# A four-layer transformer kernel whose stage loops are written out turn by turn

## The chip, the core and the metric

The kernel runs on one core of a Trainium2 chip. The core has five engines, each with an instruction stream and a sequencer of its own: TensorE (PE in the profile, its weight loads PEld), VectorE (DVE), ScalarE (ACT), GpSimd (POOL) and SyncE (SP), which here only issues DMAs. The engines meet through semaphores: an instruction adds to one when it is done, and another engine's sequencer waits until it has reached a value. The metric is the device time of one execution in microseconds (us).

## What is computed

Sixteen batches of 256 tokens of width 128 pass four layers. Each layer is an attention and a feed-forward part behind a layer norm with a shift and a scale that depend on the batch, and each result is gated and added to the tokens:

```python
x = L0_attn_x                                  # (16, 256, 128)
mod = (_silu(L0_c) @ L0_wmod).reshape(L0_c.shape[0], 6, 1, -1)
sa, ca, ga, sb, cb, gb = (mod[:, 0], mod[:, 1], mod[:, 2], mod[:, 3], mod[:, 4], mod[:, 5])
...
h = _layernorm(x, axis=-1) * (1 + ca) + sa
x = x + ga * _L0_attn_ref(h, L0_attn_W_attn, L0_attn_W_proj)
h = _layernorm(x, axis=-1) * (1 + cb) + sb
x = x + gb * _L0_ffn_ref(h, ...)
...                                            # layers 1, 2, 3 in the same form
```

Layer 0 has 64 heads of width 8 with a causal mask and a mixture of 8 experts; layer 1 has 16 heads of width 64 and a feed-forward part quantized to FP4 levels; layer 2 has one head of width 128, and as its feed-forward part a small two-layer transformer with windowed attention and a gelu part in each; layer 3 has 16 heads of width 8 without a mask and an expert layer with keys and values.

## The kernel before

The work stands in eleven stages, one after the other: small-head attention (layer 0, class `PairAttention`), experts (`ExpertsFfn`), head-pair attention (layer 1, `HeadPairAttention`), levels (`LevelsFfn`), size attention (layer 2, `SizeAttention`), window attention and gelu part (`WindowAttention`, `GatedMlp`), the same two once more, small-head attention (layer 3, again `PairAttention`), keys (`KeysFfn`). Between two stages all engines meet, and POOL clears the semaphores.

Within a stage the batches are pipelined in software. A turn of the stage works on several batches at once: on batch `first` with the first part of its steps, on batch `first - 1` with the second, and so on to a depth of 3 or 4. The order of the steps in a turn is a list written out by hand, the same for all engines, and each engine's function (`tensor`, `scalar`, `vector`, in most stages `gpsimd`, in the small-head stages `sync`) walks the list and emits its own share. Hand-overs of PSUM banks go through `Ring` and `Share`: `fill` and `take` wait until a semaphore has reached a value that counts all uses so far. `Chain.link` lets VectorE wait for one of its own results in the same way.

`all_turns` (line 320) drives this. The first `depth` turns are written out one by one. Then comes a hardware loop (`Fori`) of each engine, with 2 turns in its body (3 in the small-head stages), and the rest of the turns is written out again. Depth 3 with 2 turns in the body gives 6 passes (turns 3 to 14); depth 4 gives 6 passes of 2 or 4 passes of 3 (turns 4 to 15). A pass ends with a branch back to the start of the body (line 325), in the last pass not taken; each engine has a loop and a branch of its own and meets no other engine there. In the eleven stages each engine that is looped passes 62 times, and takes the branch back 51 times.

A `Turn` knows whether it stands in the loop: `more` is the loop's register expression there and `None` in a turn that is written out. What depends on the number of the batch (a semaphore value, the place of a batch in a tensor) is then `more * factor + plus`, which the engine's sequencer has to work out with register instructions before it can wait or issue; in a turn that is written out it is a constant. In four stages (both small-head ones, head pairs, levels) POOL has a loop of its own over 16 batches, `pool.Fori(0, BATCH)`.

Every turn with the first part live starts on VectorE with a layer norm, of which POOL computes one small power (line 246). So POOL's line 246 ticks once per turn for the first sixteen turns of such a stage, and the distance of two ticks is the length of a turn.

## Time and profile before

| | |
|---|---|
| three runs | 4205.17, 4214.51, 4213.86 us; median 4213.86 us |
| the profiled execution | 4209.13 us, of which the trace's span is 4207.3 us |
| busy in the span | PE 3462.6 us (82%), DVE 3057.0 us (73%), ACT 2147.7 us (51%), POOL 381.0 us (9%) |
| granted TensorE clock, mean | 0.909 |

Times in the trace count from the start of the span. "Busy" leaves out what a sequencer does alone: waits, register instructions, branches. The stages lie at these times:

| stage | from, to (us) | PE busy (us) | DVE busy (us) |
|---|---|---|---|
| small heads, layer 0 | 23 to 1081 | 932 | 752 |
| experts | 1081 to 1485 | 376 | 368 |
| head pairs | 1485 to 2192 | 647 | 426 |
| levels | 2192 to 2450 | 121 | 194 |
| sizes | 2450 to 2630 | 112 | 125 |
| window, first | 2630 to 2985 | 316 | 289 |
| gelu, first | 2985 to 3101 | 88 | 71 |
| window, second | 3101 to 3467 | 318 | 292 |
| gelu, second | 3467 to 3597 | 94 | 82 |
| small heads, layer 3 | 3597 to 4052 | 342 | 337 |
| keys | 4052 to 4207 | 107 | 109 |

### The profile page before, as it was taken

What the parts mean: (1) busy time and instruction counts of PE and PEld (TensorE: products, weight loads), DVE (VectorE), ACT (ScalarE), POOL (GpSimd) and SP (SyncE); (2) the same over time, 40 slices, a digit from 0 to 9 for tenths busy, and PEclk for the clock granted to TensorE, in tenths of its full rate; (3) what the DMA queues carried; (4) which work ended last, traced back from release to release, by engine and by line L of the source; (5) the groups of instructions that cost most, each with busy time, mean ns of one, the idle gap of its engine ahead of it and who ended that gap; (6) DMA issues with size and microseconds to landing.
All of it is one profiled execution on the core that took longest, in us unless ns stands there. A gap on an engine that the chain in (4) does not pass through costs nothing. (4 is left out here: it accounts for less than half of the span.)

```text
span 4207.3 us, 98481 instructions
## 1 busy us (share of the span) xinstructions
PE 3462.6 (82%) x35845; PEld 2418.0 (57%) x35845; DVE 3057.0 (73%) x7163; ACT 2147.7 (51%) x4384; POOL 381.0 (9%) x340
## 2 busy tenths in 40 slices
PE   5899899899899979999974556899779987677776
PEld 3555555555688857676753344566556656444444
DVE  4777777776699956666667767888568876777766
ACT  2566666666577734444443333677337761344431
POOL 1000000000000000000000001333023210100000
PEclk6899999999899979999997777999999998788888
DMA  3000000000100000000000000000000000000000
GB/s 103 3 4 4 4 5 4 5 4 4 37 1 0 0 36 2 2 2 2 2 15 0 0 24 15 1 0 0 14 6 1 0 1 3 17 3 3 3 2 20
DMA packets 30838, 36.64 MB, mean 9 GB/s; under 512 B 14456, under 2 KB 24720, under 8 KB 29200
## 3 DMA queue, kind: packets, MB, share of 16 engines
q1 hardware_dynamic: 30480, 31.55, 2.4%
q8 instruction: 264, 4.33, 0.4%
q14 instruction: 94, 0.77, 0.1%
HBM read 27.39 MB, written 2.18 MB: 7 GB/s over the span
## 5 line engine op out<-in xcount | busy, mean ns | idle before, releaser
L1020 DVE TENSOR_REDUCE a_row_max<-a_to_dve_bank 128x4 f32<-128x1024 f32 (+1 forms) x512 | 625.4, 1221 | 156.1 <-PE a_to_dve_bank L809 140.2
L911 ACT ACTIVATE res_arena<-a_to_act_bank 128x1024 f32<-128x1024 f32 x384 | 385.6, 1024 | 265.8 <-PE a_to_act_bank L809 130.8
L827 PE MATMUL a_to_dve_bank<-a_kT,a_qT 64*128 64x256 bf16 (+1 forms) x2560 | 217.1, 268 | 62.0 <-DVE a_row_max L1020 55.4
L3158 ACT ACTIVATE w_probs<-w_scores_bank,w_shift,w_inverse 128x128 f32<-128x128 f32 x512 | 190.9, 480 | 132.4 <-DVE w_shift L3269 132.1
L1660 ACT ACTIVATE a_probs<-a_scores_bank,a_shift 128x256 f32<-128x256 f32 (+1 forms) x512 | 210.9, 451 | 91.1 <-DVE a_shift L1717 89.5
L865 PE MATMUL a_outs<-res_arena,a_v 128*32 128x128 f32 x6144 | 251.5, 290 | 1.2 <-ACT a_featured L920 0.9
L1670 ACT COPY a_probsT<-a_turned_bank 128x512 f32<-128x512 f32 x192 | 116.4, 606 | 246.1 <-PE a_turned_bank L1584 246.0
L3186 POOL TENSOR_TENSOR w_inverse<-w_total,w_power 128x16 f32<-128x16 f32 x64 | 184.4, 2899 | 440.9 <-DVE w_total L3232 440.9
L846 PE MATMUL a_to_act_bank<-a_qT,a_kT 64*128 64x128 bf16 (+1 forms) x1792 | 207.8, 311 | 16.5 <-issue 11.3
L865 PEld LDWEIGHTS a_outs<-res_arena,a_v 128*32 128x32 f32 x6144 | 155.6, 114 | 83.0 <-issue 59.1
L902 ACT COPY a_qT<-a_to_act_bank 128x2048 bf16<-128x2048 bf16 (+1 forms) x96 | 151.6, 1580 | 61.9 <-PE a_to_act_bank L757 61.9
L827 PEld LDWEIGHTS a_to_dve_bank<-a_kT,a_qT 64*128 64x128 bf16 x2560 | 83.9, 97 | 164.9 <-DVE a_row_max L1020 106.2
L911 ACT ACTIVATE a_probs<-a_to_act_bank 128x1024 f32<-128x1024 f32 x128 | 131.1, 1024 | 76.7 <-PE a_to_act_bank L809 37.2
L1699 DVE TENSOR_TENSOR a_qk<-a_proj_bank,res_arena 128x512 f32<-128x512 f32 x128 | 88.4, 690 | 97.6 <-PE a_proj_bank L1560 97.4
L246 POOL TENSOR_TENSOR a_rstd<-a_var,a_power 128x2 f32<-128x2 f32 x64 | 44.7, 698 | 1260.3 <-DVE a_var L220 1260.3
L809 PE MATMUL a_to_dve_bank<-res_paired 64*128 64x256 bf16 (+2 forms) x1536 | 154.6, 281 | 0.0
L1560 PE MATMUL a_proj_bank<-a_hT,res_arena 128*128 128x256 f32 x512 | 145.9, 410 | 6.7 <-DVE a_qk L1699 5.5
L2775 ACT ACTIVATE f_up_raw<-f_ups_bank,f_b_up 128x256 f32<-128x256 f32 x256 | 109.2, 491 | 79.3 <-PE f_ups_bank L2729 79.3
L920 ACT COPY a_featured<-a_outs 128x512 f32<-128x512 f32 x160 | 93.9, 587 | 108.8 <-PE a_outs L865 108.8
L1715 DVE TENSOR_REDUCE a_row_max<-a_scores_bank 128x4 f32<-128x1024 f32 (+1 forms) x96 | 117.2, 1221 | 38.9 <-PE a_scores_bank L1627 38.1
L890 ACT CAST a_packed_q<-a_misc_bank 128x1536 bf16<-128x1536 f32 (+1 forms) x64 | 61.3, 958 | 164.8 <-PE a_misc_bank L735 164.6
L2738 PE MATMUL f_downs_bank<-res_arena,f_hidden 128*128 128x128 f32 x1024 | 137.0, 279 | 10.1 <-DVE f_hidden L2874 10.1
(399 smaller groups left out, 8711.0 us busy)
## 6 DMA issues: line engine op xcount, KB each, us to landing
res_gate<-gates SPq DMA_DIRECT2D x8, 1024.0 KB, 7.7
a_qT<-a_maxT SPq DMA_DIRECT2D x192, 8.0 KB
a_qT<-a_maxT SPq DMA_DIRECT2D x192, 2.0 KB
res_arena<-in_L_gate_up SPq DMA_DIRECT2D x1, 2048.0 KB
res_arena<-mod_rows SPq DMA_DIRECT2D x1, 2048.0 KB, 9.0
out<-res_x SPq DMA_DIRECT2D x1, 2048.0 KB, 8.7
cst_wmod<-in_L_wmod SPq DMA_DIRECT2D x4, 384.0 KB, 4.4
res_arena<-in_L_w SPq DMA_DIRECT2D x1, 1536.0 KB, 6.3
```

Of the source, the lines that this page charges most:

```text
L809: mm = pe.matmul(out, self.res["half_ident"][r, n, :], self.res["half_masks"][r, 2 * which + n:2 * which + n + 1, cols].broadcast_to([64, ...
L827: mm = pe.matmul(bank[:, c:c + w], self.qT[slot][r, row + u, qt * P:(qt + 1) * P], self.kT[slot][r, (row + u) // a.sets, 0:w], start=(u == ...
L846: mm = pe.matmul(out, self.kT[slot][r, head, keys], self.qT[slot][r, 4 * c + u:4 * c + u + units, queries], start=(u == 0), stop=True, ski ...
L865: mm = pe.matmul(self.outs[32 * u:32 * u + 32, col:col + P], self.v[slot][:, kb, 2 * head + half, :], self.probs[n % 4][:, half, u * P:(u ...
L902: to_act.emptied(self.nc.scalar.copy(self.qT[turn.slot(k, 3)][:, self.pack_rows * m:self.pack_rows * (m + 1), t * P:(t + 1) * P], bank[:, ...
L911: to_act.emptied(self.nc.scalar.activation(self.probs[exps % 4][:, :, :].rearrange("p a q -> p (a q)"), bank[:, :], ACT.Exp, scale=self.a. ...
L1020: to_dve.emptied(dve.tensor_reduce(self.row_max[:, qt, :, row:row + units], bank[:, :].rearrange("p (a u k) -> p a u k", a=2, u=units), AX ...
L1560: mm = pe.matmul(bank[:, i * TOK:(i + 1) * TOK], self.w[:, n * P:(n + 1) * P], self.hT[:, :], start=(i == 0), stop=True, skip_group_check= ...
L1660: ins = self.nc.scalar.activation(self.probs[n % 2][:, c, i * w:(i + 1) * w], bank[:, c * 512 + i * w:c * 512 + (i + 1) * w], ACT.Exp, bia ...
L2738: mm = pe.matmul(bank[:, t * P:(t + 1) * P], self.hidden[e % self.DEEP][:, c, t * P:(t + 1) * P], self.w_down[:, e * C + c, :], start=(t = ...
L3158: ins = self.nc.scalar.activation(self.probs[t][:, c, g, :], scored[:, at_bank:at_bank + P], ACT.Exp, bias=self.shift[:, t, c, g:g + 1], s ...
L3186: pool.tensor_tensor(self.inverse[slot][:, t, :, :].rearrange("p c h -> p (c h)"), self.total[slot][:, t, :, :].rearrange("p c h -> p (c h ...
```

## The change

`UNROLL` becomes `None` in all eight stage classes, and `all_turns` then writes out every turn with `more = None`. No step is moved on any engine; the order of the steps, the banks and the buffers stay as they are. POOL's own loops over 16 batches in four stages stay.

```diff
 def all_turns(eng, depth, unroll, go):
 
+
+    if unroll is None:
+        for first in range(BATCH + depth - 1):
+            go(Turn(first, None, depth))
+        return
     passes = (BATCH - depth) // unroll
     for first in range(depth):
         go(Turn(first, None, depth))
...
-    DEPTH, UNROLL = 4, 3
+    DEPTH, UNROLL = 4, None
...
-    DEPTH, UNROLL = 3, 2
+    DEPTH, UNROLL = 3, None
```

The last two edits stand for eight of the kind, one in each class. Lines behind `all_turns` move down by 5.

TensorE at the end of the loop's body in the head-pair stage, before. Line 325 is the loop, line 352 the wait for a free bank, ISA and REGISTER_ALU are register instructions; `a_outs_bank` takes the values of the heads, `a_scores_bank` the scores of the next turn:

```order
L1580 REGISTER_ALU
L1584 MATMUL a_turned_bank<-res_ident,a_probs 128x128 x4
L1596 REGISTER_ALU
L352 REGISTER_ALU
L1600 MATMUL a_misc_bank<-res_ident,a_heads_out 128x128 x4
L1639 MATMUL a_outs_bank<-a_v,a_probsT 64x64 x16
L325 REGISTER_ALU
L325 COMPARE_AND_BRANCH
```

The same place in the changed kernel, with the first instructions of the next turn behind it:

```order
L1589 MATMUL a_turned_bank<-res_ident,a_probs 128x128 x4
L1605 MATMUL a_misc_bank<-res_ident,a_heads_out 128x128 x4
L1644 MATMUL a_outs_bank<-a_v,a_probsT 64x64 x16
L1627 MATMUL a_scores_bank<-res_masks,res_identb 128x512 x2
L1632 MATMUL a_scores_bank<-a_qk 128x128 x8
```

The matmuls stand in the same order; the branch and the register instructions are gone.

VectorE at the end of the loop's body in the size stage, before (lines 1999 to 2622 finish a batch, 2009 scales and shifts the next norm):

```order
L1999 TENSOR_TENSOR a_scratch<-a_outs_bank,res_arena 128x256
L2620 ISA
L2620 TENSOR_TENSOR a_scratch<-a_scratch,res_gate 128x256
L40 ISA
L2622 ISA
L2622 TENSOR_TENSOR res_x<-res_x,a_scratch 128x256
L40 REGISTER_ALU
L225 TENSOR_SCALAR a_next_xhat<-res_x,a_next_mv,a_next_rstd 128x128 x2
L1978 TENSOR_TENSOR a_v<-a_fronts_bank,res_arena 128x256
L1991 RECIPROCAL a_inverse<-a_total 128x2
L40 REGISTER_ALU
L1992 TENSOR_TENSOR a_mixed<-a_outs_bank,a_inverse 128x256
```

The same place in the changed kernel:

```order
L2004 TENSOR_TENSOR a_scratch<-a_outs_bank,res_arena 128x256
L2625 TENSOR_TENSOR a_scratch<-a_scratch,res_gate 128x256
L2627 TENSOR_TENSOR res_x<-res_x,a_scratch 128x256
L225 TENSOR_SCALAR a_next_xhat<-res_x,a_next_mv,a_next_rstd 128x128 x2
L1983 TENSOR_TENSOR a_v<-a_fronts_bank,res_arena 128x256
L1996 RECIPROCAL a_inverse<-a_total 128x2
L1997 TENSOR_TENSOR a_mixed<-a_outs_bank,a_inverse 128x256
```

The register instructions between dependent vector instructions are gone, and with them those of lines 2009 and 325 that follow in the rows before.

## Rows read from the trace of the kernel before

**Rows 1.** The page: busy us, instructions; instruction queue: packets, MB, share of 16 engines.
```profile
PE 3462.6 (82%) x35845; PEld 2418.0 (57%) x35845; DVE 3057.0 (73%) x7163; ACT 2147.7 (51%) x4384; POOL 381.0 (9%) x340
...
q8 instruction: 264, 4.33, 0.4%
```

**Rows 2.** Line 325, PE, ns min/median/max: small heads 0, head pairs, small heads 3, window.
```profile
L325 PEldq COMPARE_BRANCH  x3: 3824/3892/4307, 423.1 to 798.3; - x3
...
L325 PEldq COMPARE_BRANCH  x5: 3934/4086/4173, 1688.2 to 2029.3; - x5
...
L325 PEldq COMPARE_BRANCH  x3: 3360/3615/3674, 3766.3 to 3929.5; - x3
...
L325 PEldq COMPARE_BRANCH  x6: 76/208/218, 2732.7 to 2941.5; - x6
```

**Rows 3.** Timeline of PE around the first branch back of the head-pair stage.
```profile
1687.68 1.15 PE L1639 MATMUL a_outs_bank<-a_v,a_probsT 128*64 128x64 f32 x32
1692.55 0.60 PE L1622 MATMUL a_scores_bank<-res_masks,res_identb 128*128 128x512 bf16 x2 [3.72 <-issue]
```

**Rows 4.** Windows, small heads 0, head pairs, small heads 3: first pass, then the others.
```profile
core 0: us, PE busy (x) PEld busy (x) DVE busy (x) ACT busy (x) POOL busy (x), PEclk, DMA share, GB/s
238.50:423.10 184.60, 170.27 (x2628) 105.29 (x2626) 140.47 (x237) 120.54 (x120) 9.03 (x9) 0.97 0.02 4
423.10:985.60 562.50, 512.16 (x7870) 317.64 (x7870) 422.34 (x711) 361.40 (x360) 27.10 (x27) 0.97 0.02 4
...
1607.70:1688.20 80.50, 77.42 (x823) 58.74 (x820) 53.17 (x111) 39.48 (x152) 1.39 (x2) 1.00 0.01 2
1688.20:2113.00 424.80, 396.07 (x4068) 298.60 (x4066) 265.78 (x551) 197.77 (x760) 6.95 (x10) 0.97 0.01 2
...
3688.00:3766.30 78.30, 60.82 (x848) 36.97 (x847) 62.24 (x159) 37.49 (x49) 4.64 (x9) 0.87 0.01 3
3766.30:4011.70 245.40, 192.38 (x2541) 116.55 (x2542) 187.73 (x478) 112.83 (x145) 13.92 (x27) 0.81 0.01 3
```

**Rows 5.** Windows, head pairs: turn 2 (written out), and a loop turn without a branch.
```profile
1570.38:1610.62 40.24, 38.71 (x408) 29.34 (x408) 26.41 (x56) 19.74 (x76) 0.69 (x1) 1.00 0.01 2
1735.50:1775.71 40.21, 36.52 (x386) 28.05 (x386) 26.44 (x55) 19.74 (x76) 0.69 (x1) 1.00 0.01 2
```

**Rows 6.** Windows, sizes: turn 3 (written out), one loop turn, all twelve loop turns.
```profile
2479.09:2487.21 8.12, 5.46 (x33) 4.00 (x33) 7.47 (x31) 3.38 (x11) 1.46 (x2) 1.00 0.00 0
...
2554.60:2563.68 9.08, 5.43 (x34) 4.14 (x34) 7.57 (x32) 3.84 (x12) 1.39 (x2) 1.00 0.00 0
...
2487.00:2603.20 116.20, 79.43 (x399) 61.29 (x398) 91.58 (x361) 45.42 (x133) 16.70 (x24) 0.87 0.00 0
```

**Rows 7.** Timeline of DVE in sizes: line 2620 in a written-out turn, in the loop.
```profile
2474.26 0.41 DVE L1999 TENSOR_TENSOR a_scratch<-a_outs_bank,res_arena 128x256 f32<-128x256 f32 x1
2474.71 0.43 DVE L2620 TENSOR_TENSOR a_scratch<-a_scratch,res_gate 128x256 f32<-128x256 f32 x1
...
2550.74 0.43 DVE L2620 TENSOR_TENSOR a_scratch<-a_scratch,res_gate 128x256 f32<-128x256 f32 x1 [0.16 <-DVE a_scratch L1999]
```

**Rows 8.** Windows, turn 2 (written out), then turns 3 to 14: experts, keys, second gelu, levels.
```profile
1124.64:1148.59 23.95, 23.23 (x142) 20.61 (x141) 22.82 (x74) 17.10 (x42) 0.82 (x2) 1.00 0.01 1
1148.59:1438.41 289.82, 278.72 (x1682) 247.20 (x1681) 275.40 (x877) 206.31 (x494) 11.00 (x13) 1.00 0.00 0
...
4073.60:4081.83 8.23, 6.67 (x47) 5.28 (x45) 6.75 (x32) 1.37 (x3) 0.69 (x2) 1.00 0.00 0
4081.83:4183.45 101.62, 78.50 (x402) 55.09 (x403) 81.42 (x373) 16.41 (x36) 8.35 (x13) 0.87 0.00 0
...
3487.23:3494.01 6.78, 5.29 (x29) 4.18 (x28) 5.01 (x19) 1.42 (x3) 0.69 (x1) 0.90 0.00 0
3494.01:3585.27 91.26, 68.53 (x392) 55.82 (x392) 61.06 (x217) 16.99 (x36) 8.35 (x13) 0.95 0.00 0
...
2228.98:2243.66 14.68, 7.76 (x30) 5.44 (x29) 11.45 (x30) 4.79 (x11) 0.73 (x1) 0.73 0.00 1
2243.66:2418.47 174.81, 87.16 (x337) 61.97 (x336) 138.27 (x349) 57.48 (x120) 9.58 (x13) 0.73 0.00 0
```

More of the change, by code:

```diff
@@ L1779 @@
 class SizeAttention:
-    DEPTH, UNROLL = 4, 2
+    DEPTH, UNROLL = 4, None
     BLOCKS = QT * (QT + 1) // 2
@@ L2112 @@
 class LevelsFfn:
-    DEPTH, UNROLL, I = 3, 2, 352
+    DEPTH, UNROLL, I = 3, None, 352
     def __init__(self, s, nc, res, w):
@@ L2345 @@
 class KeysFfn:
-    DEPTH, UNROLL = 3, 2
+    DEPTH, UNROLL = 3, None
     E, ES, K = 16, 32, 4
@@ L2625 @@
 class ExpertsFfn:
-    DEPTH, UNROLL = 3, 2
+    DEPTH, UNROLL = 3, None
     E, C, K = 8, 2, 2
@@ L2938 @@
 class WindowAttention:
-    DEPTH, UNROLL = 4, 2
+    DEPTH, UNROLL = 4, None
     HEADS, PAIRS, HD = 8, 4, 64
@@ L3326 @@
 class GatedMlp:
-    DEPTH, UNROLL = 3, 2
+    DEPTH, UNROLL = 3, None
     HID, H = 341, D // 2
```

## The prediction, made before the change was run

> **What bounds the kernel now.** I first read the table by stage: in most stages TensorE is the busiest engine or level with VectorE, and no stage waits for memory. So I asked what a loop costs, and where. The view by source line answers that for line 325, the loop's branch. On PE's sequencer the branch back takes 3.8 to 4.3 us in the first small-head stage (3 times), 3.9 to 4.2 us in the head-pair stage (5 times) and 3.4 to 3.7 us in the second small-head stage (3 times); in the window stage, whose body is shorter, the median is 0.208 us [rows 2]. In the other stages it is as short as there. The long ones are not hidden. In the timeline PE ends its values at 1688.83 and starts the next score matmul at 1692.55, idle for 3.72 us, and the releaser column says "issue": no semaphore was awaited [rows 3]. The instruction stream itself was late. That the instruction queue q8, with packets of 16 KB (4.33 MB in 264), moves during the whole span [rows 1] fits a sequencer that fetches code and has to fetch it again after such a branch.
>
> The second cost of a loop is register work. Where a value depends on the batch, the sequencer computes it before the wait or the instruction can go. This shows where an engine's instructions are short and follow from each other: in a written-out turn of the size stage line 2620 starts 0.04 us after line 1999 has ended (2474.26 + 0.41, then 2474.71); in the loop the same pair has a gap of 0.16 us [rows 7].
>
> What makes this case easy to price is that the kernel before holds both kinds of turn. The last turn ahead of each loop has all parts live and is written out; it does in full what a loop turn does. So each term below is a length of loop turns minus a length of the same turns without the cost.
>
> **The change, part by part.**
>
> The long branches go. In these three stages the first pass of the loop has no branch back in its length, and the others have one each [rows 4]. First small-head stage: three passes in 562.5 us against 3 x 184.6 = 553.8, so 8.7 us. Head pairs: five passes in 424.8 against 5 x 80.5 = 402.5, so 22.3 us. Second small-head stage: three in 245.4 against 3 x 78.3 = 234.9, so 10.5 us. Sum 41.5 us. The branches themselves sum to about 12.0, 20.3 and 10.6 us [rows 2]. The first stage wins back a part, since the other engines run ahead while PE stands. Head pairs pay more than the branch: the granted clock of the first pass is 1.00 and of the five others 0.97 [rows 4], so after each stall PE runs a while at the lower level, 1.2 GHz instead of 2.4. Both effects are already in the differences. DVE's and ACT's branches of the first stage lie inside PE's stall and cost nothing of their own; without PE's they go too.
>
> Here a rule bears on the sum. The Trainium skill (Runtime: NRT & Kernel Launch, section Instruction fetch mechanics) says that a taken branch to code that isn't on the chip costs a fetch, and that PE's instruction memory holds 2048 instructions. The head-pair body is some 1740 instructions (1624 matmuls and loads, and register work) and would fit by that figure, as would that of the second small-head stage; by it 22.3 + 10.5 us would not be there to gain. The rows show stalls in both, and the rows decide; that a long body stalls and a short one doesn't agrees with the rule.
>
> The rest of those three stages: in head pairs a written-out turn takes 40.24 us and a loop turn without branch 40.21 [rows 5]: no gain from register work, because PE is busy over 90% and its sequencer runs ahead. I take nothing there. For the two small-head stages I take the same reasoning and allow 2 us together over 24 loop turns.
>
> Sizes: this is the stage with the largest register cost. All twelve loop turns take 116.2 us, 9.68 each; the written-out turn 3 takes 8.12 [rows 6]. The difference, 1.56 x 12 = 18.8 us, is an upper end, since turn 3 had clock 1.00 and the twelve 0.87. A loop turn at clock 1.00 takes 9.08 [rows 6], so 0.96 x 12 = 11.5 us is due to the loop at equal clock. VectorE is busy 7.47 us of the 8.12, so it can't go much below. But in turn 3 the other engines may have been ahead, which a steady state doesn't give for nothing. The lower end is the gap of line 2620, 0.12 us [rows 7], some three times per turn: 4 us. I take 9, nearer to the matched turn.
>
> Second gelu stage: turn 2 takes 6.78, the twelve others 91.26 / 12 = 7.61 [rows 8]. That would be 9.9 us. A part of the twelve are turns with a dip of the clock, which stay; I take half, 5 us. Experts: 23.95 against 24.15, 2.4 us. Keys: 8.23 against 8.47, 2.9 us. Levels: 14.68 against 14.57, nothing (clock 0.73 in both) [rows 8]. First gelu stage: I take 1, as an estimate from the second's 5 with PE less often waiting. The two window stages: PE is the bound, and the most they can give is six short branches each, 12 x 0.208 = 2.5 us [rows 2]; I take 1.
>
> Sum: 41.5 + 2 + 9 + 5 + 2.4 + 2.9 + 1 + 1 = 64.8, say 65 us. The profiled execution took 4209.1 us, and 4209.1 - 65 = 4144. It lies 4.7 us below the median of the three runs, 4213.9, which is within their spread of 9 us; against the median the forecast is 4149 us, and I give that.
>
> What the change adds: code that has to be fetched once for each turn, instead of staying on the chip for the passes of a short loop. In the first small-head stage this is so already, as the body of 3 turns is fetched anew in each pass, at PE's full pace, and the time between branches is as long as the written-out turns'. In the short stages the written-out turn 2 is fetched fresh and is not longer than the loop turns [rows 8, 6], apart from 0.11 us in levels. So I take nothing. The waits for the gates, which VectorE now does in each turn of the first stage, are met long before; 24 of them at some 0.1 us each lie behind PE. POOL's own loops stay and are short.
>
> **The rivals.**
>
> *Only the long branches count.* The register work elsewhere hides behind other engines, and what VectorE gains it waits for PE or ACT. For: in head pairs exactly this is seen [rows 5]. Against: three stages show shorter written-out turns [rows 6, 8]. Time: 4213.9 - 41.5 = 4172, with a few us either way 4163 to 4184.
>
> *More than the matched turns show.* The 12-turn differences hold in full: 18.8 for sizes and 9.9 for gelu in place of 9 and 5, 4 more in the first gelu stage and keys, and a clock that dips less often as PE's work stands denser: 15 to 30 us more. Time 4119 to 4134.
>
> *Slower: the fetch becomes the bound.* Eight stages now run their loops from code that stays on the chip, and would fetch every turn. The twelve loop turns of experts, sizes, keys, levels and a gelu stage hold 3363, 797, 805, 673 and 784 matmuls and loads [rows 6, 8]; with the other gelu stage and some 4,000 in each window stage (an estimate from PE's 316 busy us there) it is about 15,000 of PE's 71,690. The 264 packets serve at most those 71,690 and some passes twice, so 270 instructions each [rows 1], which makes some 55 more packets. If each stalled PE as a branch does now, 3.9 us, they would cost 215 us, and the time would be 4214 - 65 + 215 = 4364. It decides from 65 / 55 = 1.2 us for each packet, where the gain is eaten up. Against: PE fetches in the first stage at the densest pace of all without an idle gap. For: VectorE and ScalarE have a smaller store, and their stages with many short instructions were never fetched for long.
>
> *The change does less than it says*: the branches go but the stall stays, because it comes from the length of the code and not from the branch. Then 4214. The passes without a branch show no such stall, so this is unlikely.
>
> **How the numbers follow.** The forecast (4135 to 4163) has 0.50. Only the long branches (4163 to 4184) 0.22. More than the matched turns (under 4135) 0.17. Something between that and no change, 4184 to 4201, 0.04. No change 0.03. Slower 0.04. About 0.3%, 13 us, is what a measurement of this kernel tells from no change. So faster 0.93, within 0.3% 0.03, slower 0.04. The range 4120 to 4184 leaves out the slow cases and the outer half of the better one.
>
> **What would show it.** In the changed kernel's trace PE has no idle gap of over 3 us with "issue" in the three attention stages; the head-pair stage is 22 us shorter and its ticks of POOL's line 246 are 40.2 us apart throughout, with the clock at 1.00; the small-head stages are 9 to 10 us shorter each. The size stage's turns are 8.3 to 9.2 us long, line 2620 follows line 1999 (then 2625 and 2004) within 0.04 us everywhere. Queue q8 has clearly more than 264 packets. The prediction is wrong if gaps with "issue" turn up at the rate of those packets, above all in experts and keys, or if turns in the short stages are as long as before.

## The result: 113 us less, where 65 were forecast

The changed kernel took 4099.65 us (median of 4 executions, 4088.61 to 4106.04); beside it the kernel before took 4212.55 (4205.17 to 4214.51). The ratio is 0.9732, with a 95% interval of 0.9707 to 0.9758. The forecast was 4149, its range 4120 to 4184. So the sign and the main mechanism held, and the size was too small by nearly half. The profiled execution of the changed kernel took 4106.04 us with a span of 4104.2, 103.1 less than the span before. The tables below account for those 103. Times are medians of the executions at the usual granted clock; one execution of `act_loops` had 0.632 and took 4996.26 us, and is left out.

The page of the changed kernel: totals by engine and the instruction queues, to be read against [rows 1].

```profile
span 4104.2 us, 89655 instructions
...
PE 3413.5 (83%) x35845; PEld 2394.4 (58%) x35845; DVE 3046.9 (74%) x7163; ACT 2149.4 (52%) x4384; POOL 380.8 (9%) x340
...
q8 instruction: 288, 4.72, 0.5%
q14 instruction: 121, 0.98, 0.1%
```

The engines execute the same number of operations as before. PE's busy time is 49 us less, because its matmuls meet the higher clock more often (the mean granted clock of the span is 0.925), and VectorE's is 10 us less; the other 54 us of the 103 are time in which PE stood idle.

Queue q8 has 24 packets more. That isn't a miscount of the third rival, which had 55: it is the sum of two movements. The run `attn_only` below, which writes out the three attention stages alone, has

```profile
q8 instruction: 233, 3.82, 0.4%
```

so these stages take 31 fewer packets than in the kernel before (264), which fits long bodies that were fetched again in each pass, and the eight other stages take 55 more, the rival's number. With PE alone written out (`pe_only`) q8 has 288 packets too, so it is PE's queue. The second instruction queue, q14, went from 94 to 121. What failed in that rival was the price: 55 packets at 3.9 us each. PE's trace has no idle gap of over 0.15 us with "issue" behind it.

Windows by stage of the changed kernel: small heads 0, experts, head pairs, levels, sizes, first gelu, second gelu, small heads 3, keys.

```profile
core 0: us, PE busy (x) PEld busy (x) DVE busy (x) ACT busy (x) POOL busy (x), PEclk, DMA share, GB/s
25.60:1068.20 1042.60, 922.62 (x13984) 571.63 (x13984) 752.58 (x1271) 642.41 (x640) 57.37 (x56) 0.96 0.03 9
1068.20:1470.10 401.90, 376.08 (x2240) 332.01 (x2240) 366.99 (x1174) 276.62 (x657) 12.80 (x16) 0.98 0.03 10
1470.10:2155.40 685.30, 639.52 (x6496) 477.02 (x6496) 423.96 (x882) 317.47 (x1217) 11.15 (x16) 0.97 0.02 7
2155.40:2404.40 249.00, 115.53 (x457) 82.27 (x457) 193.28 (x487) 81.58 (x167) 11.66 (x16) 0.71 0.02 6
2404.40:2562.40 158.00, 104.18 (x528) 79.37 (x528) 120.16 (x484) 60.84 (x177) 22.45 (x32) 0.83 0.05 16
2927.80:3040.10 112.30, 86.22 (x512) 72.59 (x512) 69.92 (x260) 24.00 (x49) 11.15 (x16) 0.94 0.04 13
3406.00:3524.50 118.50, 89.15 (x512) 71.44 (x512) 81.62 (x292) 23.99 (x49) 11.15 (x16) 0.94 0.01 4
3524.50:3962.30 437.80, 329.65 (x4512) 203.06 (x4512) 336.61 (x855) 203.06 (x257) 28.79 (x56) 0.83 0.02 6
3962.30:4094.80 132.50, 100.45 (x544) 70.27 (x544) 107.27 (x499) 21.93 (x48) 11.15 (x16) 0.90 0.00 1
```

The same stages, cut in the same way in both traces (at the semaphore with which VectorE enters each stage), in us; the last two columns are the forecast term and what was gained. "Written, registers kept" is the experiment `registers` below, which splits the gain into branches (before minus it) and register work (it minus after):

| stage | before | written, registers kept | after | forecast | gained |
|---|---|---|---|---|---|
| small heads 0 | 1060.0 | 1045.2 | 1042.6 | 9.7 | 17.4 |
| experts | 404.0 | 403.8 | 401.8 | 2.4 | 2.2 |
| head pairs | 706.8 | 685.3 | 685.4 | 22.3 | 21.4 |
| levels | 259.3 | 257.3 | 249.0 | 0 | 10.3 |
| sizes | 168.5 | 168.9 | 158.0 | 9 | 10.5 |
| first gelu | 115.5 | 114.9 | 112.3 | 1 | 3.2 |
| second gelu | 129.3 | 128.8 | 118.5 | 5 | 10.8 |
| small heads 3 | 456.4 | 445.8 | 437.9 | 11.5 | 18.5 |
| keys | 142.5 | 143.8 | 132.4 | 2.9 | 10.1 |
| two window stages | 731.8 | 731.5 | 731.3 | 1 | 0.5 |

The stages' gains sum to 104.9 us; the changed kernel enters the first of them 1.7 us later. A stage isn't measured to the tenth by one profile. Small heads 0 took 1034 to 1048 us in the twelve profiles in which neither PE nor VectorE looped there; head pairs without PE's branch stayed within 684.0 to 687.5, levels with the changed kernel's code took 246.2 to 249.8, small heads 3 436.6 to 440.8, sizes 155.4 to 158.1, and the two window stages 724.9 to 733.1 over all runs, so their 0.5 us is nothing.

The stall at the end of a pass is gone. PE's timeline of the changed kernel at the place in the head-pair stage that [rows 3] shows of before:

```profile
start us, us, engine line op out<-in xcount [idle before <-releaser]
...
1669.17 1.15 PE L1644 MATMUL a_outs_bank<-a_v,a_probsT 128*64 128x64 f32 x32
1670.26 0.60 PE L1627 MATMUL a_scores_bank<-res_masks,res_identb 128*128 128x512 bf16 x2
```

The score matmul starts before the last value matmul has ended, in place of 3.72 us of standing with "issue" behind it. And the gated addition of the size stage, VectorE's timeline of the changed kernel (lines 2004 and 2625 are 1999 and 2620 of before, [rows 7]):

```profile
2546.78 0.42 DVE L2004 TENSOR_TENSOR a_scratch<-a_outs_bank,res_arena 128x256 f32<-128x256 f32 x1
2547.23 0.42 DVE L2625 TENSOR_TENSOR a_scratch<-a_scratch,res_gate 128x256 f32<-128x256 f32 x1
2547.69 0.43 DVE L2627 TENSOR_TENSOR res_x<-res_x,a_scratch 128x256 f32<-128x256 f32 x1
```

The second starts 0.45 us after the first, which lasts 0.42: 0.03 us between them, in a turn that stood in the loop before (there 0.16).

### The profile page after: what moved, and what is told of

Read it like the earlier page. It is cut to its first block and busy times, and to the rows that moved or that the text cites. A ratio compares the mean times of both kernels' runs of the same rounds, so it can differ in the third digit from the quotient of the medians.

```text
span 4104.2 us, 89655 instructions
## 1 busy us (share of the span) xinstructions
PE 3413.5 (83%) x35845; PEld 2394.4 (58%) x35845; DVE 3046.9 (74%) x7163; ACT 2149.4 (52%) x4384; POOL 380.8 (9%) x340
## 5 line engine op out<-in xcount | busy, mean ns | idle before, releaser
L916 ACT ACTIVATE res_arena<-a_to_act_bank 128x1024 f32<-128x1024 f32 x384 | 384.7, 1024 | 228.5 <-PE a_to_act_bank L814 112.0
L832 PEld LDWEIGHTS a_to_dve_bank<-a_kT,a_qT 64*128 64x128 bf16 x2560 | 81.6, 96 | 168.9 <-DVE a_row_max L1025 100.5
L2743 PE MATMUL f_downs_bank<-res_arena,f_hidden 128*128 128x128 f32 x1024 | 137.0, 279 | 10.8 <-DVE f_hidden L2879 10.8
L3030 PE MATMUL w_proj_bank<-res_arena,w_hT 128*128 128x512 f32 x256 | 138.2, 650 | 8.7 <-DVE w_hT L2940 8.7
```

Of the source, the lines that this page charges most:

```text
L832: mm = pe.matmul(bank[:, c:c + w], self.qT[slot][r, row + u, qt * P:(qt + 1) * P], self.kT[slot][r, (row + u) // a.sets, 0:w], start=(u == ...
L916: to_act.emptied(self.nc.scalar.activation(self.probs[exps % 4][:, :, :].rearrange("p a q -> p (a q)"), bank[:, :], ACT.Exp, scale=self.a. ...
L3030: proj.filled(pe.matmul(bank[:, :], self.hT[slot][:, self.SPANS[t]], self.w[:, c * self.INNER:(c + 1) * self.INNER], start=True, stop=True))
```

## Experiments

### Which part: one engine, one group of stages

**pe_only, dve_only.** The written-out form on PE alone, and on VectorE alone; the other engines keep their loops. The edit, for `pe_only` at eight places:

```diff
-            all_turns(pe, at.DEPTH, at.UNROLL, lambda turn: at.tensor(pe, turn))
+            all_turns(pe, at.DEPTH, None, lambda turn: at.tensor(pe, turn))
```

> Only TensorE's turns are written out; VectorE, ScalarE, GpSimd and SyncE keep their loops. Theory A (VectorE's register work is what lengthens the short stages): the three attention stages gain some 42 to 50 us, since only PE's branches were late, the short ones next to nothing; 4162 to 4172 us. Rival C (PE's register work leaves PE idle, and so lets its clock drop): levels 249, second gelu 118, keys 132 us as in the changed kernel; 4095 to 4115 us.

> Only VectorE's turns are written out. Theory A: the long branches on PE stay (11 of 3.4 to 4.3 us), and the short stages gain what the changed kernel gains there, some 40 us: 4165 to 4180 us. Rival C (PE's register work counts): below 10 us gained, 4200 to 4212 us.

Measured: `pe_only` 4172.31 us, ratio 0.9905 [0.9889, 0.9922]; `dve_only` 4153.98 us, 0.9865 [0.9848, 0.9881]. With PE alone the head pairs fall from 706.8 to 687.0 and small heads 3 from 456.4 to 443.3, but small heads 0 stays at 1059.0, and the short stages stay too (levels 258.4, sizes 168.6, second gelu 128.4, keys 142.1). With VectorE alone it is the other way round: levels 246.6, keys 133.7, second gelu 119.8, sizes 163.7, while small heads 0 and head pairs stay (1058.3, 708.9) and small heads 3 loses 6.9 us (449.5). So most of what the short stages gain, they gain on VectorE. Sizes is the exception, with 4.8 of its 10.5 us; with ScalarE alone looped (`act_loops` below) it took 161.8 in place of 158.0, so a part of the rest is ScalarE's. `dve_only` gained 55 us, more than was expected of it (4165 to 4180), since small heads 3 and, within their spread, the windows came on top of the short stages.

**attn_only.** The written-out form on all engines, for the two kinds of attention that have long bodies.

```diff
-    DEPTH, UNROLL = 4, 3
+    DEPTH, UNROLL = 4, None
...
-    DEPTH, UNROLL = 3, 2
+    DEPTH, UNROLL = 3, None
```

> Both small-head stages and the head-pair stage are written out on all engines, the eight other stages keep their loops. If the stages add up without effect on each other: 57 us less, as the traces give it by stage (17 + 21 + 19), so 4155 us. If a part of what the trace of the changed kernel shows in these stages is the luck of the clock's phase, only the 41.5 us that I had worked out: 4171 us.

Measured: 4150.49 us, 0.986 [0.9844, 0.9877]. 1037.5, 685.3 and 438.9 us for the three attention stages, the others as before (levels 258.1, keys 143.0).

### Branch or register work

**one_pass.** Meant to keep the register work and to take the branches back away, by one pass over all the turns.

```diff
-    with eng.Fori(0, passes) as n:
-        for u in range(unroll):
+    with eng.Fori(0, 1) as n:
+        for u in range(passes * unroll):
```

> Every loop is made a loop of one pass that holds all its turns: no branch goes back any more, but each turn still has its values and addresses worked out in registers. Theory A (in the attention stages the branch is the cost, in the short stages the register work is): small heads 0, head pairs and small heads 3 become 9 to 17, 21 and 10 to 18 us shorter, levels, sizes, gelu and keys keep their 259, 168, 129 and 142 us; 4160 to 4172 us in all. Rival B (the branch back is the cost everywhere, also where it takes 0.2 us): as fast as the changed kernel, 4095 to 4110 us, with levels at 249, second gelu at 118 and keys at 132 us.

Measured: 4106.12 us, 0.9752 [0.9736, 0.9768], and 89755 instructions. The compiler folded the single pass: the 3302 plain register instructions of VectorE are 11 here. So this is the changed kernel over again, and tells nothing between the two causes. It serves as a repetition: each stage is within 2 us of the changed kernel's.

**registers.** All turns written out, but the turn's number comes from a register that the compiler can't foresee.

```diff
-    with eng.Fori(0, passes) as n:
+    count = eng.alloc_register()
+    eng.reg_mov(count, 1)
+    with eng.Fori(0, 2):
+        eng.reg_alu(count, count, 1, ALU.logical_shift_right)
+    for p in range(passes):
+        n = eng.snap(count, min_val=0, max_val=passes - 1)
         for u in range(unroll):
             go(Turn(depth + u, n * unroll, depth))
+        eng.reg_add(count, count, 1)
```

> All turns written out on all engines, so that no branch goes back, but the number of the pass stands in a register that the compiler can't see through: each turn works out its waits and addresses in registers as in the kernel before. Theory A (register work is the cost in the short stages): levels 259, sizes 168, second gelu 129, keys 142 us as before, and the attention stages as in the changed kernel (1043, 685, 438 us); 4150 to 4160 us in all. Rival B (the branch back, also the short one, is the cost everywhere): levels 249, sizes 158, second gelu 118, keys 132; 4100 to 4110 us.

Measured: 4167.76 us, 0.9903 [0.9887, 0.992]. From 4209.66 before, that is 42 us for the branches, and 68 from there to the changed kernel for the register work. The second number carries the distance between sessions, as `one_pass`, which is the changed kernel over again, took 4106.12 and not 4099.65; by the stage table, from single profiles, it is 49 and 56. The total lies above the 4150 to 4160 expected, mostly because small heads 3 keeps 7.9 us of register work. The stage table shows where each sits: the branches in the three attention stages (14.8, 21.5 and 10.6 us), the register work in levels, sizes, keys, second gelu and small heads 3 (8 to 11 each). In head pairs register work costs nothing, as the prediction had it.

**six.** Six turns in the body, two passes, in each stage.

```diff
-    DEPTH, UNROLL = 4, 3
+    DEPTH, UNROLL = 4, 6
```

> The loops stay, with 6 turns in the body and 2 passes: one branch back in each stage in place of 3 or 5, all register work kept. Theory A: short stages as before (levels 259, sizes 168, second gelu 129, keys 142 us), the attention stages lose all long branches but one each: 4162 to 4175 us. Rival B: the short stages get four fifths of the changed kernel's gain, levels 251, sizes 160, second gelu 120, keys 134: 4115 to 4130 us.

Measured: 4170.8 us, 0.9914 [0.9898, 0.9931]. PE's branches back, line 325, over the whole kernel:

```profile
L325 PEldq COMPARE_BRANCH  x22: 76/151/4133, 608.7 to 4140.8; - x22
```

There are 11 loops and two passes each; six branches to the start of a body are 3.70 to 4.13 us long, in the three attention stages and now also in experts and in both windows, whose bodies are three times as long as before. Experts took 407.4, 3 us more than before; of the windows the second took 369.8 (3 more) and the first 363.1 (2 less), which is within their spread. Fewer branches, but more of the bodies are long. Second gelu and keys took 125.7 and 137.4, less than the 129 and 142 expected under theory A: with 6 turns in the body VectorE has 790 fused register instructions in place of 1024, so the run didn't keep all register work.

### Which register work

In VectorE's stream of before there are two sorts of register instructions: 3302 plain ones, which mostly compute the value that a wait compares with, and 1024 fused ones, which mostly compute a tile's address. The next runs put back one sort, on VectorE alone, into the changed kernel.

**reg_waits.** Wait values from a register, addresses constant.

```diff
+            if depth <= first < BATCH:
+                n, at = eng.snap(count, min_val=0, max_val=BATCH - 1), first - depth
+                eng.wait_ge = lambda sem, value: wait_ge(sem, n + (value - at))
             go(Turn(first, None, depth))
```

> The changed kernel, all turns written out, but on VectorE every wait of the turns that stood in the loops compares with a value that is computed in a register from the turn's number; tile addresses stay constants, the other engines are untouched. Some 3,570 register instructions come back on VectorE (the kernel before had 3,302). Theory 'a register instruction costs its own time': the instruction after it starts later by the 0.05 us or more that it takes, since VectorE's instructions wait for each other; VectorE's short stages then lose what they had won by VectorE alone: levels some 257 us long, keys 142, second gelu 128, sizes 163; in all 4135 to 4150 us. Theory 'the register-held wait value costs' gives the same here. Theory 'it is the addresses in registers': no loss, 4095 to 4108 us.

**spare_shifts.** Waits and addresses constant, one idle register instruction ahead of each wait.

```diff
+        def after_a_shift(sem, value):
+            eng.reg_alu(count, count, 1, ALU.logical_shift_right)
+            met[:] = sem, value
+            wait_ge(sem, value)
```

> The changed kernel, but on VectorE one register shift, whose result the following wait does not use, stands ahead of each wait in the same turns; the waits compare with constants, addresses are constants. Some 4,460 register instructions on VectorE. Theory 'a register instruction costs its own time': a loss a little above that of the kernel with computed wait values, by the ratio of the counts: 4145 to 4165 us, levels 257 to 260 us. Theory 'the register-held wait value costs' (the sum is cheap, but the wait can't be set up before it is known): nearly no loss, 4098 to 4110 us, levels 249 to 251 us.

**reg_addresses.** Addresses from a register, wait values constant.

```diff
+def ds(n, size, step=None):
+    step = step or size
+    if NOW:
+        count, at = NOW
+        n = count * step + (n - at * step)
+    return bass.ds(n, size)
```

> The changed kernel, but on VectorE every tile address that depends on the batch is computed in a register from the turn's number, in the turns that stood in the loops; the waits compare with constants, the other engines are untouched. 794 fused register instructions come back (the kernel before had some 1,040 on VectorE), and 61 plain ones. Theory 'the address costs, the wait value doesn't': a fused register instruction stands between a wait and the instruction that uses the address, and starts only when the wait has ended; the step from one gated addition to the next is 0.60 us again in place of 0.46. Second gelu 124 to 129 us, levels 254 to 258, keys 138 to 143, in all 4128 to 4150 us. Rival 'only wait values and addresses together cost, through the sequencer's sum of work': short stages within 2 us of the changed kernel's, 4100 to 4115 us.

Measured: `reg_waits` 4120.0 us, 0.9792 [0.9777, 0.9807]; `spare_shifts` 4127.33, 0.9816 [0.9801, 0.9831]; `reg_addresses` 4138.43, 0.984 [0.9823, 0.9856]. Over the changed kernel's 4099.65 that is 20, 28 and 39 us. Their traces have 3821, 5503 and 61 plain instructions on VectorE and 153, 160 and 805 fused ones (the expectations counted lower for the first two). The profiled executions lie 10, 21 and 30 us above that of the changed kernel, in the same order, so the sizes are good to about 10 us; by both counts 805 fused ones cost at least twice what 3821 plain ones do. VectorE's timeline of `reg_waits`, then of `reg_addresses`, at the same three operations of the second gelu stage (only the line numbers differ):

```profile
3468.24 0.42 DVE L3506 TENSOR_TENSOR g_scratch<-g_outs_bank,res_arena 128x256 f32<-128x256 f32 x1
3468.70 0.42 DVE L2641 TENSOR_TENSOR g_scratch<-g_scratch,res_gate 128x256 f32<-128x256 f32 x1
3469.16 0.42 DVE L2643 TENSOR_TENSOR res_x<-res_x,g_scratch 128x256 f32<-128x256 f32 x1
```

```profile
3482.77 0.42 DVE L3515 TENSOR_TENSOR g_scratch<-g_outs_bank,res_arena 128x256 f32<-128x256 f32 x1 [0.21 <-PE g_outs_bank L3433]
3483.36 0.42 DVE L2650 TENSOR_TENSOR g_scratch<-g_scratch,res_gate 128x256 f32<-128x256 f32 x1 [0.17 <-DVE g_scratch L3515]
3483.92 0.42 DVE L2652 TENSOR_TENSOR res_x<-res_x,g_scratch 128x256 f32 x1
```

With computed wait values the operations follow each other every 0.46 us, as with constants. With computed addresses it is 0.59 and 0.56. Each of these operations waits for the one ahead of it. The plain instruction for the wait's value is done while the operation ahead still runs: in `reg_waits` it starts at 3468.25, 0.01 us after the operation at 3468.24. The fused one for the address begins only when the operation ahead has ended: in `reg_addresses` that of line 2650 starts at 3483.23, and the operation at 3482.77 ended at 3483.19. Its own duration on this line of `reg_addresses` is:

```profile
L2650 DVEq FUSED_REGOPS  x38: 69/80/94, 1142.1 to 3527.6; - x38
```

69 to 94 ns, and the idle gap grows by 0.10 to 0.14 us. The view by window then shows the two short stages of `reg_addresses`, second gelu and keys, at what they took before (129.3 and 142.5), with the clock of before too (0.91 and 0.84):

```profile
3412.50:3540.40 127.90, 93.30 (x512) 75.55 (x512) 81.80 (x292) 23.93 (x49) 11.13 (x16) 0.91 0.01 3
3981.40:4125.00 143.60, 108.60 (x544) 76.89 (x544) 108.24 (x499) 21.88 (x48) 11.13 (x16) 0.83 0.00 1
```

First gelu, of the same class, stayed at 112.1, and the runs don't say why. The expectation for levels, 254 to 258, missed: 251.5. The totals of `reg_waits` and `spare_shifts` lie between the ranges of their theories. Levels stayed at 249.4 and 249.5 there: a plain register instruction ahead of a wait costs levels nothing. `spare_shifts` adds that a plain instruction isn't free either: experts, where over a thousand stand between short operations, went from 401.8 to 410.5 us.

### Small heads 0

**dve_loop_heads, act_loops.** VectorE keeps its loop in the function that both small-head stages call; and ScalarE keeps its loops everywhere.

```diff
-            all_turns(dve, at.DEPTH, at.UNROLL, lambda turn: at.vector(dve, turn))
+            all_turns(dve, at.DEPTH, 3, lambda turn: at.vector(dve, turn))
```

> The changed kernel, but VectorE keeps its loop of three turns in the first small-head stage alone. Theory 'VectorE's branch back (2.85 us, three times) is itself late in this stage once PE's is gone': the stage is 1050 to 1060 us, and the ticks of POOL's line 246 show one of some 64 us in each three; in all 4108 to 4118 us. Rival 'VectorE has room for its own branch': ticks of 61.3 us throughout, stage within 1034 to 1048 us, which is how far it spread in kernels that have the same code there, 4096 to 4106 us in all.

> The changed kernel, but ScalarE keeps its loops in all eight kinds of stage, with branches back and register work. Theory 'ScalarE's branch of 2.85 us in the first small-head stage ends last when PE's is gone': that stage is 5 to 10 us longer (1048 to 1053 us), as with only PE written out. Rival 'VectorE's branch alone was late there': within the spread of that stage, 1034 to 1045 us. Elsewhere both say at most 5 us together, since ScalarE waits for VectorE and PE. In all 4100 to 4118 us.

Measured: `dve_loop_heads` 4121.78 us, 0.9795 [0.9779, 0.9811], small heads 0 at 1058.9. The edit reaches small heads 3 too, which its expectation overlooked: that stage took 447.9 in place of 437.9, and this explains why the total is above the 4108 to 4118 expected. There VectorE goes on within 0.4 us of its branch, so those 10 us aren't a stall; register work is what is left. `act_loops` 4109.53 (three executions), 0.9755 [0.9738, 0.9773], small heads 0 at 1048.2, at the upper end of the spread. PE's timeline of `dve_loop_heads` after VectorE's first branch back, at 426.2:

```profile
427.21 0.49 PE L814 MATMUL a_to_act_bank<-res_paired 64*128 64x256 bf16 x4
430.67 0.40 PE L832 MATMUL a_to_dve_bank<-a_kT,a_qT 64*128 64x128 bf16 x8 [2.97 <-DVE a_row_max L1025]
```

PE has no branch here and stands all the same, 2.97 us, for VectorE's line 1025. The ticks of GpSimd's line 246 show it once in three turns; of this kernel:

```profile
492.69 0.70 POOL L246 TENSOR_TENSOR a_rstd<-a_var,a_power 128x2 f32<-128x2 f32 x1 [24.32 <-DVE a_var L220]
554.24 0.70 POOL L246 TENSOR_TENSOR a_rstd<-a_var,a_power 128x2 f32<-128x2 f32 x1 [24.32 <-DVE a_var L220]
619.31 0.69 POOL L246 TENSOR_TENSOR a_rstd<-a_var,a_power 128x2 f32<-128x2 f32 x1 [27.87 <-DVE a_var L220]
```

61.55 us, then 65.07. Three such turns make some 11 of the 16 us between this stage and the changed kernel's; the rest is within the spread. In `pe_only`, where PE has no branch either, VectorE stands idle three times for 2.7 to 2.8 us with "issue" behind it. So VectorE's branch alone costs as much as PE's and VectorE's together, and the stage gains only when both are gone. For ScalarE's it isn't settled: 5.6 us over the changed kernel's stage, but other kernels with ScalarE written out spread as far.

### Levels, and the granted clock

**warm_levels.** The changed kernel, with 12 more matmuls of 128 columns ahead of each of PE's five steps in a turn of levels, into banks that are overwritten. In each step the wait for the bank now stands ahead of the wait for the data, with the added matmuls between them.

```diff
+            for _ in range(self.WARM):
+                pe.matmul(bank[:, 0:P], self.res["identb"][:, :], self.res["masks"][:, 0, :], start=True, stop=True, skip_group_check=True)
```

> The changed kernel with 12 small bf16 matmuls more at each of PE's five steps of a turn in the levels stage, written to the step's own bank before its data is awaited and overwritten by the step. Theory D (the turn of 13.7 us there is held by matmuls at the lower clock, 0.71 granted on the mean): the clock is granted nearly throughout and the stage becomes 8 to 20 us shorter than 249 us although PE has more to do; 4080 to 4095 us in all. Rival E (VectorE holds the stage, whatever PE's clock): the stage keeps its 249 us or grows by up to 10 us.

Measured: 4120.77 us, 0.9796 [0.9779, 0.9813], 21 more than the changed kernel. Levels took 278.1 in place of 249.0; PE was busy 183.3 us in it in place of 115.5, and the granted clock was 0.74 in place of 0.71. The added matmuls bought hardly any clock and stood on the path.

**reg_both.** Both sorts of register work on VectorE: the two edits above together. **levels_drag.** The changed kernel with four copies of one column more in each turn of levels on VectorE.

```diff
+                for n in range(self.EXTRA):
+                    dve.tensor_copy(self.extra[:, n:n + 1], self.below[:, 0:1])
```

> The changed kernel, but on VectorE both the wait values and the batch-dependent tile addresses are computed in registers, in the turns that stood in the loops; PE, ScalarE and GpSimd are untouched and there is no branch. Theory 'VectorE's register work is all of the register share': as with register work kept on all engines, levels 256 to 258 us, sizes 166 to 169, keys 143 to 144, in all 4155 to 4168 us. With the costs of the two halves simply added (20 and 38 us over the changed kernel) it would be 4158. For the levels stage alone the two halves gave 0.4 and 2.5 us: added they give 252, and the theory 'a turn that no longer fits the beat of the granted clock loses more than its own lengthening' gives 256 to 258.

> The changed kernel with four copies of one column (128x1) more on VectorE in each turn of the levels stage, together some 0.3 to 0.4 us a turn and 5 to 6 us over 16 turns. Theory 'a turn that no longer fits the beat of the granted clock loses more than its own lengthening': the ticks of 13.7 us become a cycle with turns of 15 us or so, the stage is 8 us longer or more, 257 to 260 us. Rival 'costs add up': ticks of 14.0 us, the stage 254 to 255 us. Second rival 'the copies hide in VectorE's wait': 249 us. In all 4105 to 4112 us.

Measured: `reg_both` 4151.05 us, 0.9864 [0.9848, 0.988], levels 257.7. `levels_drag` 4110.14, 0.9768 [0.9751, 0.9784], levels 256.0. `reg_both` is below the 4155 to 4168 of its theory, mostly by sizes (162.9, where 166 to 169 were expected): VectorE's register work isn't all of the register share. In levels the two sorts gave 0.4 and 2.5 us alone and 8.7 together. And the copies add 3.9 us to VectorE's busy time of the stage (193.28 to 197.18) but 7.0 to its length. Taken from the slowest profile of the same code (249.8) it is still 7.9 and 6.2. Ticks of GpSimd's line 246 in levels, of the changed kernel and then of `levels_drag`:

```profile
2314.77 0.73 POOL L246 TENSOR_TENSOR f_rstd<-f_var,f_power 128x2 f32<-128x2 f32 x1 [12.93 <-DVE f_var L220]
2328.42 0.73 POOL L246 TENSOR_TENSOR f_rstd<-f_var,f_power 128x2 f32<-128x2 f32 x1 [12.93 <-DVE f_var L220]
2342.08 0.73 POOL L246 TENSOR_TENSOR f_rstd<-f_var,f_power 128x2 f32<-128x2 f32 x1 [12.93 <-DVE f_var L220]
```

```profile
2300.97 0.73 POOL L246 TENSOR_TENSOR f_rstd<-f_var,f_power 128x2 f32<-128x2 f32 x1 [13.15 <-DVE f_var L220]
2314.73 0.73 POOL L246 TENSOR_TENSOR f_rstd<-f_var,f_power 128x2 f32<-128x2 f32 x1 [13.04 <-DVE f_var L220]
2330.14 0.73 POOL L246 TENSOR_TENSOR f_rstd<-f_var,f_power 128x2 f32<-128x2 f32 x1 [14.68 <-DVE f_var L220]
2344.68 0.73 POOL L246 TENSOR_TENSOR f_rstd<-f_var,f_power 128x2 f32<-128x2 f32 x1 [13.81 <-DVE f_var L220]
```

The changed kernel's turn is 13.66 us, each time. With the copies it is 13.8, then 15.4, then 14.5 and again down to 13.8. Windows cut at the changes of the granted clock, again the changed kernel and then `levels_drag`:

```profile
2289.50:2296.30 6.80, 3.03 (x18) 2.26 (x16) 5.25 (x13) 2.65 (x5) 0.00 (x0) 1.00 0.00 0
2296.30:2303.10 6.80, 3.64 (x11) 2.60 (x12) 6.13 (x18) 2.14 (x6) 0.73 (x1) 0.50 0.00 0
```

```profile
2302.80:2309.60 6.80, 3.11 (x18) 2.28 (x17) 5.36 (x15) 2.57 (x5) 0.00 (x0) 1.00 0.00 1
2309.60:2319.80 10.20, 6.73 (x17) 4.31 (x18) 7.00 (x24) 2.97 (x7) 0.73 (x1) 0.50 0.00 0
```

PE has 2.4 GHz (1.00) for 6.8 us and 1.2 GHz (0.50) for 6.8 us, and the turn of the changed kernel is the sum of the two, 13.6: the same matmuls meet the same level in each turn. A turn that is a little longer moves against this until the low level lasts 10.2 us once, and 17 matmuls fall into it where 11 did. That turn is 15.4 us long. The kernel before had this cycle in levels with turns of 13.8 to 15.6 us, and three such long spells once the stage was full; the changed kernel has none. But its hold isn't firm. `one_pass`, which does the same work there, slipped once without anything added, with a spell of 10.2 us from 2280.5:

```profile
2271.64 0.73 POOL L246 TENSOR_TENSOR f_rstd<-f_var,f_power 128x2 f32<-128x2 f32 x1 [12.89 <-DVE f_var L220]
2285.63 0.73 POOL L246 TENSOR_TENSOR f_rstd<-f_var,f_power 128x2 f32<-128x2 f32 x1 [13.26 <-DVE f_var L220]
2300.80 0.73 POOL L246 TENSOR_TENSOR f_rstd<-f_var,f_power 128x2 f32<-128x2 f32 x1 [14.44 <-DVE f_var L220]
```

That turn is 15.17 us long. `reg_addresses` held turns of 13.7 us and then slipped once too. So the cost of a lengthening goes with the number of such slips, and one can come by chance.

**mix.** The changed kernel, with PE and ScalarE looped in levels, in search of something faster.

```diff
-            all_turns(pe, f.DEPTH, f.UNROLL, lambda turn: f.tensor(pe, turn))
+            all_turns(pe, f.DEPTH, 2, lambda turn: f.tensor(pe, turn))
```

> The changed kernel, but in the levels stage PE and ScalarE keep their loops (VectorE is written out there). It asks whether the 246.6 us of the levels stage with only VectorE written out, against 249.0 with all, is a gain. Theory 'in levels PE's slower clock after longer waits sets the turn, and VectorE alone decides': levels 246 to 247 us and 4096 to 4100 us in all. Rival 'the difference is spread between executions': levels 249 to 250 us, ratio to the changed kernel 1.000. Either way the rest of the stages as in the changed kernel.

Measured: 4104.77 us (4095.65 to 4105.98), 0.9746 [0.9733, 0.9759]. Levels took 247.3, and `dve_loop_heads`, which has the changed kernel's code there, 246.2, so the difference that the run asked about was spread. No kernel of this study is faster than the changed one.

## Why the prediction fell short

Step by step, by its own terms:

- **The long branches, 41.5 us.** Right in sum: 42 us by `registers`, 47 by its three stages. Head pairs 22.3 against 21.5 measured, small heads 3 10.5 against 10.6. In small heads 0 8.7 were forecast and 14.8 went; part of that is the spread of the stage. The sentence that VectorE's and ScalarE's branches "lie inside PE's stall and cost nothing of their own; without PE's they go too" did no harm to this forecast, as all went at once, but "nothing of their own" is wrong: VectorE's branch costs as much when PE's is gone (1058.9 us).
- **Head pairs and register work, nothing.** Right: 685.3 and 685.4 us, ticks 40.3 us apart from turn 2 on. The clock of the stage rose from 0.95 to 0.97.
- **Experts 2.4, windows 1, sizes 9.** Right within 1.5 us: 2.2, 0.5 and 10.5. Windows is below what a profile resolves, and for sizes luck has a share: 9 was picked between 4 and 18.8. The measured 10.5 lies near the difference at equal clock, 11.5, which the prediction had and lowered. The size stage's turns are 8.1 to 9.4 us long.
- **Levels, nothing.** The step that failed most plainly, as the gain was 10.3 us. It compared turn 2, written out and 14.68 us long, with the loop's mean of 14.57 [rows 8], and took them as the same. Turn 2 is still part of the filling, and takes 14.70 in the changed kernel too; that kernel's turns fall from 15.0 and 14.7 over 14.2 and 13.9 to 13.66, and stay there. A loop's last turn ahead of its body isn't yet a steady turn.
- **Keys 2.9 and second gelu 5.** Mis-sized, 10.1 and 10.8. In keys turn 2 took 8.23 where the changed kernel's turn 2 and all later ones take 7.7 to 7.8, so here it isn't the filling. The window of turn 2 ends with a tick of turn 3, which stands in the loop, and so holds the loop's own set-up ahead of line 213. Before, then after:

```profile
4080.72 0.49 DVE L213 BATCH_NORM_STATS2 f_stats<-res_x 128x6 f32 x2 [0.34 <-DVE f_weight L2503]
```

```profile
3979.44 0.49 DVE L213 BATCH_NORM_STATS2 f_stats<-res_x 128x6 f32<-128x128 f32 x2
```

  That is 0.3 of the 0.55 us; the matched turn had a part of the cost in it that it was to be free of. In the gelu stage the difference was seen (9.9 us) and halved, on the ground that turns with a dip of the clock stay. They didn't: the steady turn is 6.7 us, one in four or five was 8.7 before and none is now. They went with the register work: with it kept and no branch (`registers`) the stage is at 128.8 us.
- **First gelu 1.** Mis-sized, 3.2.
- **Small heads 3 and 0, 2 us for register work.** Mis-sized: 7.9 in small heads 3 alone. The reasoning was taken over from head pairs, where PE is busy over 90%. In small heads 3 PE is busy 78% of the loop (192.38 of 245.40 us, [rows 4]), and VectorE's chain counts.
- **The fetch, nothing.** Right: 55 more packets in the eight stages, and no idle gap of over 0.15 us with "issue" in PE's trace.

The step that failed is thus the price of register work outside head pairs: in levels, keys, second gelu and small heads 3 it was forecast at 0, 2.9, 5 and 1 us, together 9, and measured at 10.3, 10.1, 10.8 and 7.9, together 39. Most of the remaining shortfall is in small heads 0, where it can't be told from spread.

Of the rivals, "more than the matched turns show" came nearest. It named all the sources, among them a clock that dips less often, and put them at 15 to 30 us; it was 48. What it lacked was that the loss in levels doesn't show in the written-out turn at all, and the one in keys by less than a third (2.9 of 10.1).

How long a body may be is where the runs and the Trainium skill (Runtime: NRT & Kernel Launch, section Instruction fetch mechanics) agree in part. It gives most engines room for 512 instructions and PE for 2048, in blocks of 256, and says that a taken branch whose target isn't in the current window of two pages forces a fetch. For PE neither size agrees with the trace: bodies of 1,742 and 1,823 instructions stall, less than 2048, and one of 821 (windows) doesn't, more than two blocks. For the other engines the trace agrees with a window counted in blocks: in `six` ScalarE's body of the window stages has 359 instructions both times, and the instruction behind its branch back comes 0.28 us later in the first stage and 2.71 in the second. Length alone doesn't decide there. In the kernel before, VectorE's 482 instructions in small heads 0 stall for 2.8 us and its 334 in small heads 3 don't. That it is the branch that brings the stall agrees: written out, the same code shows none.

What stays open: whether ScalarE's branch in small heads 0 costs anything by itself, how much of that stage's 17.4 us is spread, which engines hold the part of sizes that VectorE doesn't, why first gelu doesn't react to computed addresses, and why the waits of `reg_waits` cost 3 us in keys (135.4) and nothing in the second gelu stage.

## What to carry to other kernels

A loop has two prices. The branch back is the visible one, and it counts only where the body is long: take its length, and look at every engine's branch, since one that is hidden behind the longest can become the bound when that is gone, as VectorE's did in small heads 0. The other is address computation: in a chain where each operation waits for the one before, each computed address added 0.10 to 0.14 us here, while a computed wait value was mostly ready in time; so of a loop in which VectorE's chain is the bound, make the addresses constants first, on that engine alone.

To price what a loop costs, don't take the one full turn ahead of it as the steady state: it can still belong to the filling (levels), and a window that ends in the next turn holds the start of the loop (keys). Count the register instructions behind waits on the chain. Where the granted clock goes up and down with the turn, a short lengthening can cost more than itself (3.9 us made 7.0 in levels, one stage of one kernel).

## What the hardware showed that was not expected

- Small additions don't add up: 0.4 and 2.5 us alone were 8.7 together in levels, and 3.9 us of copies made 7.0. A turn of 13.66 us that nearly matches two spells of 6.8 us of the granted clock, one at 1.00 and one at 0.50, repeats itself for many turns; with turns a little longer the low spell is 10.2 us long once in four or five turns, and in `one_pass` it was so once with nothing added.
- More work on PE hardly raised its clock: with 960 matmuls added to levels the mean went from 0.71 to 0.74, and the stage took 29 us more.
- A stall on PE or on VectorE alone costs the stage as much as all at once: small heads 0 took 1059.0 us with PE written out, 1058.3 with VectorE, 1058.9 with all but VectorE, and 1034 to 1048 with all. For ScalarE this isn't shown (1048.2).
- The same body can stall or not by where it stands: ScalarE's 359 instructions in the two window stages of `six`, 0.28 and 2.71 us.
